# A four-layer network on one core: order of copies, loads, semaphore clears and of the end of attention changed

**Trace summary.** One profiled execution on the slowest core, in us unless ns is written; L12 is line 12 of the kernel. 1 busy time (PEld: TensorE's weight loads), 2 busy tenths in 40 slices (PEclk: granted clock), 3 DMA queues, 4 the chain that ended last, 5 costly groups with the idle time before them and its releaser, 6 DMA issues. The chain is left out here.

```text
span 1025.3 us, 12736 instructions
## 1 busy us (share of the span) xinstructions
PE 945.7 (92%) x4562; PEld 488.2 (48%) x4566; DVE 714.5 (70%) x1311; ACT 464.9 (45%) x767; POOL 434.6 (42%) x444
## 2 busy tenths in 40 slices
PE   8999887889999999878999998999999999999997
PEld 5677554423333333344555645623752464265324
DVE  3677564578888878557777773767686687759673
ACT  3333154247766666755575462612461345125311
POOL 2222456454444334026344361186138406830860
PEclk9999999779999999999999998999999999999999
DMA  9600044312211220030000001000000000000000
GB/s 315 241 16 16 16 141 113 107 47 68 62 48 51 63 63 2 1 146 1 16 16 1 17 0 44 1 1 1 21 1 1 1 21 0 1 1 22 1 1 21
DMA packets 28958, 43.68 MB, mean 43 GB/s; under 512 B 6528, under 2 KB 22096, under 8 KB 28496
## 3 DMA queue, kind: packets, MB, share of 16 engines
q1 hardware_dynamic: 28896, 42.87, 13.4%
HBM read 31.38 MB, written 11.27 MB: 42 GB/s over the span
## 5 line engine op out<-in xcount | busy, mean ns | idle before, releaser
L2214 POOL TENSOR_TENSOR l_scaled<-l_X,l_source 128x512 f32<-128x512 f32 x112 | 135.6, 1240 | 141.1 <-ACT l_X L2284 124.0
L1134 DVE TENSOR_REDUCE l_nmax<-banks 128x1 f32<-128x512 f32 (+1 forms) x165 | 147.9, 929 | 35.1 <-PE banks L1243 34.2
L1089 ACT ACTIVATE l1b_PT<-banks 128x512 f32<-128x512 f32 (+1 forms) x176 | 134.1, 793 | 67.0 <-PE banks L1256 66.7
L1243 PE MATMUL banks<-l_KQ 96*128 96x512 bf16 x240 | 81.8, 394 | 8.0 <-DVE l_nmax L1134 5.2
L1256 PE MATMUL banks<-l_KQ 99*128 99x512 bf16 x256 | 85.6, 388 | 3.1 <-ACT l1b_PT L1089 2.1
L2297 ACT ACTIVATE l_hhi<-l_h 128x512 f16<-128x512 f32 (+1 forms) x24 | 15.1, 630 | 129.4 <-DVE l_h L2409 129.4
L2633 PE MATMUL banks<-l_scaled,l_cbm 128*64 128x512 f32 x224 | 59.5, 613 | 10.7 <-POOL l_scaled L2214 9.2
L1270 PE MATMUL banks<-l1b_PT,l1b_V 128*32 128x512 f32 x512 | 68.2, 605 | 0.0
L2383 DVE TENSOR_TENSOR l_decayed<-banks,l_right_decay 128x512 f32<-128x512 f32 x56 | 38.4, 686 | 37.9 <-PE banks L2633 37.9
L2655 PE MATMUL banks<-l_decayed,w_place 64*128 64x512 f32 x224 | 63.2, 641 | 0.0
L1816 PE MATMUL banks<-l_xhi,l_ternary 128*128 128x512 f16 x128 | 49.3, 385 | 9.0 <-DVE l_h L1746 9.0
(11 more groups left out here) (346 smaller groups left out, 2073.8 us busy)
## 6 DMA issues: line engine op xcount, KB each, us to landing
l_split<-l1a_parts SPq DMA_DIRECT2D x16, 384.0 KB, 3.4
l_KQ<-l_split SPq DMA_DIRECT2D x48, 128.0 KB, 2.8
l_KQ<-l_split SPq DMA_DIRECT2D x16, 192.0 KB, 3.1
l_KQ<-l_split SPq DMA_DIRECT2D x48, 64.0 KB, 2.8
w_ternary<-l_tern_out SPq DMA_DIRECT2D x7, 384.0 KB, 2.3
l_raw<-in_w_gate_up SPq DMA_DIRECT2D x2, 1024.0 KB, 9.8
out<-x SPq DMA_DIRECT2D x4, 512.0 KB, 3.3
w_qkv<-in_w_qkv SPq DMA_DIRECT2D x2, 768.0 KB, 5.9
```

The costliest lines, as they stand in the source:

```text
L1089: nc.scalar.activation(PT[:, first:first + size, :], source, ACT.Exp, scale=SCALE).then_inc(p_ready, 1)
L1134: nc.vector.tensor_reduce(nmax[:, H % 2, first:first + size], source, axis=AX.X, op=ALU.max, negate=True).then_inc(smax_read, 1)
L1243: last = nc.tensor.matmul(ps[bank + m][:, :], KQ[pairs, QUERY, g, j, t * P:(t + 1) * P], KQ[pairs, KEY, g, j, :], start=True, stop=True)
L2214: nc.gpsimd.tensor_tensor(by_head(scaled[:, (2 * u + m) % 4, :]), by_head(X[:, T, :]), spread(source[:, level, T, :]), ALU.mult).then_inc( ...
```

**Old kernel.**

| | before |
|---|---|
| median of 3 runs (lowest to highest) | 1026.82 us (1026.48 to 1027.84) |
| the profiled execution's own time / its span | 1027.12 us / 1025.3 us |
| busy: TensorE / VectorE / ScalarE / GpSimd | 945.7 / 714.5 / 464.9 / 434.6 us |
| mean granted clock of TensorE | 0.973 |
| granted clock by stretch: 105-125, 125-137, 137-177 us | 0.91, 1.00, 0.91 |
| granted clock by stretch: 187-192, 192-202, 202-207, 207-217, 217-222 us | 0.83, 1.00, 0.53, 0.50, 0.76 |
| blocks that clear semaphores | 6, the first from 114.5 (VectorE's drain) to 115.1 us |
| add_experts of one batch on VectorE / normalising one batch on ScalarE | 1.67 / 2.07 us |
| last add to x ends; the last store is issued; its landing | 1019.0; 1019.03; 5.1 us (the four stores: 3.0 to 5.1, median 3.3) |
| loads of 64 to 128 KB of keys and queries, issue to landing | 2.8 us |

**Reference program.**

```python
x  = L0_attn_x
xn = _layernorm(x, axis=-1)
x  = x + _L0_attn_ref(xn, ...) + _L0_ffn_ref(xn, ...)      # linear attention; layer0 of the kernel
xn = _layernorm(x, axis=-1)
x  = x + _L1_attn_ref(xn, ...) + _L1_ffn_ref(xn, ...)      # latent attention, routed expert; layer1
xn = _layernorm(x, axis=-1)
x  = x + _L2_attn_ref(xn, ...) + _L2_ffn_ref(xn, ...)      # decay scan, ternary weights; layer2
xn = _layernorm(x, axis=-1)
x  = x + _L3_attn_ref(xn, ...) + _L3_ffn_ref(xn, ...)      # state space model, ternary weights; layer3

# inside layer1 (16 heads, 256 wide, latent 64)
kv_d, q_d = lin(x, Wkv_d, bkv_d), lin(x, Wq_d, bq_d)
k = concat([lin(kv_d, Wk_u, bk_u), rope(lin(x, Wrk, brk))])
q = concat([lin(q_d, Wq_u, bq_u), rope(lin(q_d, Wrq, brq))])
out = lin(softmax(q k^T * scale) v, Wo, bo)
S = softmax(xf @ router_w + router_b); G, idx = top_k(S.T, k)
y = zeros.at[idx].add(G * (xf[idx] @ expert_w + expert_b))
```

**Patch.**

- Semaphores of all scopes are collected and cleared in two blocks, after `layer1` and after `layer3`, instead of six.
- x's second batch has a load of its own, in SyncE's queue ahead of the raw ternary weights; VectorE waits for that batch alone, and for the other two one batch later.
- `project1`, ScalarE: the copy of the next batch's turned input stands behind the first rounding of both parts, ahead of the second roundings.
- `project1`, TensorE: two matmuls with an unused result (bank 4) stand ahead of each of the last six pairs of first scores.
- End of `attend1`: the last batch's experts' product is weighted by ScalarE and added to x by GpSimd, not by VectorE; VectorE normalises the last head group ahead of add_experts(1); ScalarE copies the last turned output ahead of the next layer's normalised input.
- `layer3`: the last batch is stored in three pieces (two tiles, one, one) instead of one.

```diff
--- before.py
+++ after.py
@@ -52,6 +52,7 @@
 
     def __init__(self, nc, ctx):
         self.nc, self.ctx, self.sems = nc, ctx, 0
+        self.in_use = []
 
     def sb(self, name, shape, dt=F32):
         return self.ctx.enter_context(self.nc.sbuf_tensor(name, shape, dt))
@@ -63,23 +64,22 @@
 def scoped(k, ctx, layer):
 
 
-    sems = []
-
-    def give_back():
-        with k.nc.Block() as block:
-            @block.gpsimd
-            def _(pool):
-                k.nc.clear_and_free_semaphores(sems)
-
-    ctx.callback(give_back)
-
     def sb(name, shape, dt=F32):
         return ctx.enter_context(k.nc.sbuf_tensor(f"{layer}_{name}", shape, dt))
 
     def sem(name):
-        sems.append(k.nc.alloc_semaphore(name=f"{layer}_{name}"))
-        return sems[-1]
+        k.in_use.append(k.nc.alloc_semaphore(name=f"{layer}_{name}"))
+        return k.in_use[-1]
     return sb, sem
+
+
+def give_back(k):
+
+    with k.nc.Block() as block:
+        @block.gpsimd
+        def _(pool):
+            k.nc.clear_and_free_semaphores(k.in_use)
+    k.in_use = []
 
 
 
@@ -357,13 +357,15 @@
             shifts(0)
             copy_turned(0)
             make_ste()
-            dve.wait_ge(k.x_loaded, 16 * (B - 1))
+            dve.wait_ge(k.x1_loaded, 16)
             for b in range(B):
                 if b:
                     groups.compare(dve, own, b - 1)
                     take_attended(b - 1)
                     groups.finish(dve, own, b - 1)
                     add_out(b - 1)
+                if b == 1:
+                    dve.wait_ge(k.x_loaded, 16 * (B - 2))
                 statistics(b + 1)
                 groups.scale_step(dve, b, 0)
                 shifts(b + 1)
@@ -719,9 +721,12 @@
                                                 scale=rstd[:, t:t + 1])
                 last.then_inc(xn_ready, 1)
 
-            for b in range(B):
+            def copy_turned(b):
                 act.wait_ge(xt_made, b * 2 + 1)
                 nc.scalar.activation(xnT[:, 0, :], ps[0][:, :], ACT.Identity).then_inc(xt_act, 1)
+
+            copy_turned(0)
+            for b in range(B):
                 act.wait_ge(lat_made, b + 1)
                 nc.scalar.activation(latT[:, :], ps[6][:, :], ACT.Identity, bias=B_LAT).then_inc(lat_ready, 1)
                 act.wait_ge(lmax_ready, b + 1)
@@ -739,6 +744,8 @@
                 act.wait_ge(krot_done, b * 2 + 2)
                 act.wait_ge(qrot_done, b * 2 + 2)
                 round_part(b, 1, kqr, 0, first_ready)
+                if b + 1 < B:
+                    copy_turned(b + 1)
                 act.wait_ge(rest_ready, b * 2 + 1)
                 round_part(b, 0, kq1, 1, second_ready)
                 act.wait_ge(gt_made, b + 1)
@@ -893,6 +900,9 @@
                 if b + 1 < B:
                     turn_input(b + 1)
             for i in range(2, PAIRS):
+                for _ in range(2):
+                    nc.tensor.matmul(ps[4][:, :], early.KQ[0:ROWS, QUERY, 0, 0, 0:P], early.KQ[0:ROWS, KEY, 0, 0, :],
+                                     start=True, stop=True)
                 first_scores(i)
             pe.wait_ge(y_read, B * 2)
             pe.wait_ge(early.smax_read, PAIRS)
@@ -995,6 +1005,9 @@
         room_made = sem("room_made")
         picked = sem("picked")
         weight_made = sem("weight_made")
+        weight_ready = sem("weight_ready")
+        weighed = sem("weighed")
+        weighed_added = sem("weighed_added")
         block = ctx.enter_context(nc.Block())
 
         def query_unit(G, slot):
@@ -1079,6 +1092,8 @@
                     split_maxima(G + 1)
             pool.wait_ge(var_ready, 1)
             nc.gpsimd.tensor_tensor(rstd[:, :], rstd[:, :], k.minus_half[:, 0:TT], ALU.pow).then_inc(rstd_ready, 1)
+            pool.wait_ge(weighed, 1)
+            nc.gpsimd.tensor_tensor(k.x[:, B - 1, :, :], k.x[:, B - 1, :, :], y0[:, B - 1, :, :], ALU.add).then_inc(weighed_added, 1)
 
         @block.scalar
         def _(act):
@@ -1115,11 +1130,16 @@
                     if i == 10 and g == GROUPS - 1:
                         take_turned(b, 0)
             take_output(HEAD_GROUPS - 1)
+            act.wait_ge(weight_ready, 1)
+            for t in range(TT):
+                last = nc.scalar.activation(y0[:, B - 1, t, :], y0[:, B - 1, t, :], ACT.Identity,
+                                            scale=weight[:, (B - 1) * TT + t:(B - 1) * TT + t + 1])
+            last.then_inc(weighed, 1)
+            take_turned(B - 1, 1)
             act.wait_ge(shift_ready, 1)
             for t in range(TT):
                 nc.scalar.activation(k.xn[:, t, :], k.x[:, 0, t, :], ACT.Identity, bias=shift[:, t:t + 1],
                                      scale=rstd[:, t:t + 1])
-            take_turned(B - 1, 1)
 
         @block.vector
         def _(dve):
@@ -1212,17 +1232,19 @@
                             next_trial(G + 1)
             choose()
             dve.wait_ge(weight_made, 1)
-            own.link(nc.vector.tensor_copy(weight[:, :], ps[1][:, 0:B * TT]))
+            nc.vector.tensor_copy(weight[:, :], ps[1][:, 0:B * TT]).then_inc(weight_ready, 1)
+            dve.wait_ge(weight_ready, 1)
             add_experts(0)
             own.settle()
             norm_stats(k, dve, own, lambda t: k.x[:, 0, t, :], stats, mv, rstd, var_ready)
+            normalise(HEAD_GROUPS - 1)
             add_experts(1)
             dve.wait_ge(rstd_ready, 1)
             nc.vector.scalar_tensor_tensor(shift[:, :], mv[:, :, 0], -1.0, rstd[:, :], ALU.mult, ALU.mult).then_inc(shift_ready, 1)
-            normalise(HEAD_GROUPS - 1)
-            for b in range(2, B):
+            for b in range(2, B - 1):
                 add_experts(b)
             own.settle()
+            dve.wait_ge(weighed_added, 1)
             for half in range(2):
                 add_out(B - 1, half, half)
 
@@ -2169,10 +2191,13 @@
         def _(sp):
             sp.dma_start(w.up[:, :, :, :].rearrange("p u c n -> p u (c n)"), w.scratch[:, 0:2, 0:CT * FF]).then_inc(up_loaded, 16)
             sp.dma_start(w.down[:, :, :].rearrange("p j n -> p (j n)"), w.scratch[:, 2, :]).then_inc(down_loaded, 16)
-            for b in range(B):
+            for b in range(B - 1):
                 sp.wait_ge(x_done, b * TT + TT)
                 sp.dma_start(k.x_out[:, b], k.x[:, b, :, :]).then_inc(stored, 16)
-            sp.wait_ge(stored, 16 * B)
+            for first, end in ((0, 2), (2, 3), (3, 4)):
+                sp.wait_ge(x_done, (B - 1) * TT + end)
+                sp.dma_start(k.x_out[:, B - 1, first:end], k.x[:, B - 1, first:end, :]).then_inc(stored, 16)
+            sp.wait_ge(stored, 16 * (B + 2))
 
         @block.gpsimd
         def _(pool):
@@ -2733,6 +2758,7 @@
             part(k, aps, loaded)
         k.x0_loaded = k.sem("x0_loaded")
         k.x0_rest_loaded = k.sem("x0_rest_loaded")
+        k.x1_loaded = k.sem("x1_loaded")
         k.x_loaded = k.sem("x_loaded")
         sems = {}
         for group, parts in loads.items():
@@ -2747,8 +2773,9 @@
             for group in ("small", "w0", "ffn0"):
                 for tile, view in loads[group]:
                     sp.dma_start(tile[:], view).then_inc(sems[group], 16)
+            sp.dma_start(k.x[:, 1, :, :], x_in[:, 1]).then_inc(k.x1_loaded, 16)
             load_raw(sp)
-            for b in range(1, B):
+            for b in range(2, B):
                 sp.dma_start(k.x[:, b, :, :], x_in[:, b]).then_inc(k.x_loaded, 16)
             for group in ("w1", "w2", "w3"):
                 for tile, view in loads[group]:
@@ -2763,13 +2790,16 @@
                 @block.sync
                 def _(sp):
                     load_all(sp, lambda sp: None)
-                    sp.wait_ge(k.x_loaded, 16 * (B - 1))
+                    sp.wait_ge(k.x1_loaded, 16)
+                    sp.wait_ge(k.x_loaded, 16 * (B - 2))
                     sp.wait_ge(k.x0_loaded, 16)
                     sp.wait_ge(k.x0_rest_loaded, 16)
         weight_scopes[0].close()
         for n, layer in ((1, layer1), (2, layer2), (3, layer3)):
             if n in layers:
                 layer(k)
+            if n in (1, 3):
+                give_back(k)
             weight_scopes[n].close()
         if layers[-1] < 3:
             stored = k.sem("stored")
```

**Outcome.** Change in run time: -2.3%.

The changed kernel takes 1002.99 us (median of 6 runs, 1001.53 to 1003.59) against 1026.88 us: ratio 0.9766, interval 0.9753 to 0.9779, or 23.9 us less. The profiled spans are 1000.4 and 1025.3 us, mean granted clock 0.986 and 0.973.

A forecast was written before the change was run, and what follows sets the result against it. Where the change acts, TensorE was taken to wait mostly for hand-overs, so terms nearly add: 7.5 + 4 + 1.5 + 2 + 2 + 2.4 + 2 = 21.4 us, less about 1 us for overlap, giving 1006.5 us, range 1001 to 1014.

The forecast's parts named there:

- the shorter waits: In project1, ScalarE's earlier copy lets TensorE restart 2.8 us sooner, three times; 2.5 us credited each, 7.5 us in all.
- TensorE's granted clock: In project1, the clock falls behind the gaps, to 0.57 over 177 to 187 us; shorter gaps bring back 4 us.
- GpSimd's chain: In project1, not shortened: its rstd still ends at 143.5 us and holds VectorE's shift, so 2.5 us credited, not 2.8.
- The first layer: VectorE waited 5.38 us for x's second batch; raw weights come about 1.3 us later, so 2 us saved.
- The unused matmuls under the first scores: Fillers in idle pauses of about 0.5 us keep the clock of 0.5 from 202 to 217 us up in part: 1.5 us.
- The clears: Four fewer blocks of semaphore clears, some 0.6 us each: 2.4 us saved.
- The end of attention: ScalarE's 2.07 us of normalising no longer precedes the last turned copy, and VectorE's last group goes sooner: 2 us.
- The last store: At the kernel's end, a last piece of 128 KB lands in about 3 us instead of 5.1: 2 us.
- The strongest way to the other side: Fillers and GpSimd's chain hand back project1's gain, raw weights' delay stalls the first layer: about 1029 us; chance of slower 0.02.

**Why the prediction was right in its total, and which of its terms were off.**

The change took the time from 1026.88 to 1002.99 us (ratio 0.9766). The main cause is the second layer's projection stage: moving ScalarE's copy of the turned input ahead of the second roundings took 13.6 of the 24.9 us between the two profiled spans. With that copy put back in the changed kernel the stage took 80.50 us again, as before the change (80.44), against 66.83. With that copy moved alone in the kernel before it fell to 69.38. The prediction, 1006.5 us in a range of 1001 to 1014, named this stage and 11.5 us for it.

**Its split between idle time and clock was the wrong way round.** The prediction gave 7.5 us to the shorter waits and 4 us to TensorE's granted clock. With the copy left late and TensorE's pauses only filled with unused matmuls, the stage still lost 8.4 us: behind the filled pauses its clock stayed at 1.00. Stretch by stretch, from each batch's first products to the next's (the last to the first scores; granted clock in brackets):

| us | before | pauses filled | changed |
|---|---|---|---|
| start to batch 1 | 22.10 (0.92) | 22.09 (0.92) | 17.80 (1.00) |
| batch 1 to 2 | 20.15 (0.92) | 18.46 (1.00) | 18.53 (1.00) |
| batch 2 to 3 | 20.12 (0.92) | 18.46 (1.00) | 17.48 (0.90) |
| batch 3 to first scores | 18.07 (0.72) | 13.05 (1.00) | 13.02 (1.00) |

The last row, 5.05 us, is all clock. The second row gives 1.69 us of clock with the pauses filled. In the first row 1.46 us is clock: in the kernel before with the copy alone moved, where the clock stayed low (0.91), it is 19.26. The third row gives none, as the changed kernel's clock was low there too: four products took 3.34 us, and 3.31 before. That makes 8.2 us of clock. The order of work itself is worth 22.10 - 19.26 = 2.84 us the first time, as TensorE's pause before the products falls from 3.58 to 0.87 us, then -0.07 and 2.64 us: 5.4 in all, where 2.5 us each had been forecast. So the term for the clock was too small by 4.2 us and the one for the order too large by 2.1. The clock's was sized from one window (0.57 over 10 us of the last batch), and the last batch alone gave 5 us.

**Why the order gave nothing between batches 1 and 2.** The prediction had seen that GpSimd's chain was not shortened, but took off 0.3 us for it in every batch. In this stretch of the changed kernel VectorE's shift waits 3.67 us for GpSimd's rstd, VectorE's addition behind it takes 2.08 us instead of 0.69, and TensorE then waits 2.39 us for VectorE before it may turn the next input. The wait at the one end of the batch became a wait at the other. In the next stretch TensorE ran later at its low clock, the shift waited 1.61 us, the addition took 0.69, and the next turn waited for nothing. In all four profiled kernels with the copy moved the clock was low in that stretch (0.88 to 0.90), so whether the wait would return there at full clock stays open.

**The first layer gave 4.6 us, not 2** (5.3 with the shorter pause at its end). The prediction deducted a delay of the raw weights. They did come 1.4 us later (21.11 against 19.70 us), but VectorE, no longer held by its wait of 5.38 us for x, was ahead of them, so the first layer's products with its prepared weights started 2.85 us sooner, and they ran at full clock: 3.62 instead of 5.38 us. The second part, 1.8 us, is not surely the change's: with only the clears changed the same products waited 3.18 us and still took 3.69 us, though in the other three profiled kernels with the wide wait they took 5.38. Not the place of the load gave this, but the narrower wait: with the load put back behind the raw weights the second layer started at 109.79 us, against 109.87.

**The unused matmuls under the first scores give nothing that shows**, where 1.5 us was forecast. Without them that stage took 11.97 us against 11.87, and attention 230.55 against 230.77. VectorE's maxima set the pace there at 1.13 us a pair, and behind the stage comes a pause of 2.6 us that they do not fill; the granted clock over the next 10 us was 0.61 with them and 0.59 without.

**The clears were over-priced at 0.6 us each.** Two clears alone, in place of six, shortened three pauses of TensorE, at the start of the second layer, of its attention and of the fourth layer, by 0.7, 0.6 and 0.7 us. Behind attention, where two clears became one, the pause grew by 0.1 us, as clearing all semaphores at once takes GpSimd 0.9 us against 0.4 for the first layer's. That is 1.9 us where 2.4 had been forecast. The timed ratio of 0.9979 (0.9948 to 1.001) can't tell it from none, and the stages of the last two layers took no less in the changed kernel (577.80 us against 577.64).

**The end of attention gave 1.2 us, not 2.** From the copy of the experts' weights to the last add to x went 12.80 us before and 11.61 after. ScalarE's copy no longer waits behind 2.07 us of normalising, but TensorE first ends the matmuls that keep it busy there (1.88 us from 410.26 on), and turns the last head group at 411.98, 0.8 us after VectorE's division. The attention stage as a whole gave 2.28 us; the other 1.1 us lies in its middle, where no edit acts, and stays open.

**The last store gave 3.0 us, not 2, and part of that is luck.** Its landing fell from 5.1 to 1.7 us, not to 3; the estimate came from loads of 64 to 128 KB that took 2.8. But the undivided last store of 512 KB landed in 5.1, 4.8, 4.8 and 3.0 us in four profiled kernels, and the last piece of 128 KB in 1.7, 1.7, 1.7 and 3.5 us in four others. The Trainium skill, page "DMA: Bandwidth & Descriptors", in the part on one DMA of the GpSimd path and its two cost components, has a fixed cost of about 2.0 us that does not depend on size. The stores here go by SyncE's queue; their 1.7 us stand a little under that figure, and the 3.5 us above it.

The errors of single terms were of both signs and cancelled in part: too little was given to the clock, the first layer and the store, too much to the order, the unused matmuls, the clears and the end of attention. The total came out 3.5 us below the forecast. The strongest way to the other side, in which GpSimd's chain hands everything back, happened for the order of work in one stretch of three, but not for the clock.

**What to carry to other kernels.**

Where TensorE pauses for some 3.5 us between stretches of work, price the clock behind the pause from rows at either level, beside the pause: here the clock was 8.2 of 13.6 us, and four unused matmuls in each of three pauses, one added line, gave 8.4 us without touching the order. Then follow the hand-over that was not moved (here GpSimd to VectorE to TensorE), as it becomes the next wait. Before a load is moved forward, look whether the wait names more loads than the consumer needs; narrowing it gave the gain here, wherever the load stood in the queue.

**What the runs showed of the hardware.**

- The same pause does not always cost the same clock. Behind pauses of 3.58 us identical instructions took 20.15 us at a granted clock of 0.92 in the kernel before and 23.48 us at 0.78 in the changed kernel with the copy put back. Behind pauses of 1.80 us and 0.94 us the same four products took 3.47 us in one kernel, 1.96 in another and 3.63 in a third. The Trainium skill, page "TensorE: Matmul & The Clock Gate", in the part on what is actually happening, says that the clock follows how busy TensorE has been recently; the filled pauses agree (1.00 behind each of the three). What decides between equal pauses stays open. For this program it moves a profile by some 3 us: without the unused matmuls the projection stage, unedited, took 69.69 instead of 66.83 us.
- VectorE is held up by GpSimd. The addition of two SBUF tensors of 128x512 took 2.08 us beside a GpSimd subtraction and 0.69 us without one. The weighted sum of one batch took 3.76 us beside GpSimd's addition of 128x1024, against 1.67, and GpSimd's own took 2.47 us. An addition of 128x4 with one SBUF input took 1.50 us beside GpSimd and 0.17 us without. The Trainium skill, page "GPSIMD Engine Reference", in its specifications, says that the two engines share their SBUF interfaces and contend when VectorE's instruction has two SBUF inputs; the first two rows agree. Moving one batch's sum from VectorE to GpSimd thus saved VectorE 1.67 us and cost it 2.1 us.
- A clear of semaphores is not a fixed cost: 0.4 us for one scope's, 0.9 us for those of the first two layers together.
